# Attention of a graph network rewritten: plain f32 q and k, scores as four 32-row tiles into four PSUM banks, units of four heads

## What was changed

In both attention layers q and k stay unsplit f32. A matmul takes the 32 rows of one head; the four heads of one chunk of 128 features lie in four row tiles of the array and write to four banks. The 12 stacking DMAs per graph, `parts` and `stacks` are gone. The loop runs over units of four heads, 96 of them over the 32 graphs: scores of unit u+1, transposes of u-1, mix of u-2, q and k of u+2. All other PSUM results go in a fixed order through four shared banks, each with one semaphore for filled and one for emptied. In `l2` the reciprocals of the sums are now spread and transposed, and weigh the mixed result in its transposed form, in place of transposing it forth and back; the bias `sbias` is made on ACT there instead of DVE. One copy of transposed probabilities in twelve moves from ACT to DVE. The small memsets of `gate` are gone.

```diff
-        parts = sb("parts", [P, CT, 4, NODES], F32R)
...
-
-        stacks = [sb(f"stacks{n}", [P, PER_TILE, CT, 2, NODES], F32R) for n in range(2)]
...
+        qk_sb = [sb(f"qk{n}", [P, 2, NODES]) for n in range(2)]
...
-        neg_scores = sb("neg_scores", [P, 2 * PER_TILE, RT, NODES])
-        probs = sb("probs", [P, 4, RT, NODES])
-        probs_t = sb("probs_t", [P, 2 * PER_TILE, RT, NODES])
+        neg_scores = [sb(f"neg_scores{n}", [P, PER_TILE, RT, NODES]) for n in range(2)]
+        probs = [sb(f"probs{n}", [P, PER_TILE, RT, NODES]) for n in range(2)]
+        probs_t = [sb(f"probs_t{n}", [P, PER_TILE, RT, NODES]) for n in range(2)]
...
-        s_ps = [ps(f"s_ps{n}", [P, RT, NODES]) for n in range(2)]
-        t_ps = [ps(f"t_ps{n}", [P, RT, NODES]) for n in range(2)]
-        o_ps = ps("o_ps", [P, 512])
-        c_ps = ps("c_ps", [P, 512])
-        f_ps = [ps(f"f_ps{n}", [P, 512]) for n in range(2)]
-        a_ps = [c_ps, f_ps[0]]
+        s_ps = [ps(f"s_ps{n}", [P, RT, NODES]) for n in range(PER_TILE)]
+        m_ps = [ps(f"m_ps{n}", [P, 512]) for n in range(4)]
...
+        def live(u):
+
+            return 0 <= u < units
+
+        def bank_fills():
+
+
+            order = [("ht", 0, 0), ("ht", 0, 1), ("q", 0), ("k", 0), ("q", 1), ("k", 1), ("v", 0, 0), ("v", 0, 1)]
+            for u in range(units + after):
+                b, g = u // CT, u % CT
+                turned = [[("t", u - 1, n)] if live(u - 1) else [] for n in range(PER_TILE)]
+                q, k = ([(name, u + 2)] if live(u + 2) else [] for name in "qk")
+                order += turned[0]
+                if g == 0:
+                    order += [("ht", b + 1, 0), ("ht", b + 1, 1)] if b + 1 < graphs else []
+                else:
+                    order += q
+                order += [("o", u - 2)] if live(u - 2) else []
+                order += turned[1]
+                if g == 0:
+                    order += q + turned[2] + k + turned[3]
+                    order += [("y", b - 2, 1)] if not masked and b > 1 else []
+                else:
+                    order += k + turned[2]
+                    order += [("inv", b - 1, 0)] if not masked and g == 1 and b > 0 else []
+                    order += [("v", b + 1, g - 1)] if b + 1 < graphs else []
+                    order += turned[3]
+                    if b > 0 and g == 1:
+                        order += [("turn", b - 1, t) for t in range(RT)] if masked else [("inv", b - 1, 1),
+                                                                                       ("inv", b - 1, 2)]
+                    if b > 0 and g == 2 and not masked:
+                        order += [("y", b - 1, 0)]
+            return {use: (n % 4, n // 4) for n, use in enumerate(order)}
...
+        def wait_free(eng, *use):
+
+            assert use == next(in_turn), use
+            bank, before = fills[use]
+            wait(eng, emptied[bank], before)
+            return m_ps[bank], filled[bank]
+
+        def wait_filled(eng, *use):
+
+            bank, before = fills[use]
+            eng.wait_ge(filled[bank], before + 1)
+            return m_ps[bank], emptied[bank]
+
+        def wait_stored(eng, *use):
+
+            bank, before = fills[use]
+            eng.wait_ge(emptied[bank], before + 1)
...
+        def turned_on_act(u, n):
+
+            return n == 1 or (n == 3 and u % CT != 1)
...
-            def stack(b, parity):
-
-                wait(sp, scores_ready, HEADS * (b - 1))
-                sp.wait_ge(qk_split, 6 * b + 6)
-                for place in range(PER_TILE):
-                    rows_of = parts[HD * place:HD * (place + 1)]
-                    for n, part in enumerate((slice(1, 3),
-                                              slice(1, 4, 2),
-                                              slice(0, 3, 2))):
-                        sp.dma_start(stacks[parity][HD * n:HD * (n + 1), place].bitcast(F32),
-                                     rows_of[:, :, part].bitcast(F32)).then_inc(stacked[place], 16)
...
-            def split_qk(b, i):
-                if i == 0:
-                    for place in range(PER_TILE):
...
-                to, bank = parts[:, t, 1 + n], f_ps[n][:, 0:NODES]
...
+            def store_qk(u, n):
+                if not live(u):
+                    return
+                wait(act, scores_ready, u - 1)
+                bank, freed = wait_filled(act, "qk"[n], u)
+                to = qk_sb[u % 2][:, n]
                 if masked:
-                    nc.scalar.activation(to, bank, ACT.Identity, bias=qk_bias_sb[:, n, t:t + 1],
...
                 else:
-                    nc.scalar.copy(to, bank).then_inc(qk_hi_made, 1)
...
+            def make_sbias(b):
+                handover.wait_loaded(act, layer, adj_loaded, b)
+                wait(act, scores_read, CT * heads_per * (b - 1))
+                nc.scalar.mul(sbias[b % 2][:], adj_sb[:], 1.0 / scale).then_inc(sbias_made, 1)
...
+            def store_pt(u, n):
+                if not live(u) or not turned_on_act(u, n):
...
+                bank, freed = wait_filled(act, "t", u, n)
+                if live(u - 2):
+                    wait_filled(act, "o", u - 2)
+                nc.scalar.copy(probs_t[u % 2][:, n].rearrange("p k n -> p (k n)"), bank[:]).then_inc(freed, 1)
...
+            def spread_inv(b):
+                act.wait_ge(inv_made, b + 1)
+                if b > 0:
+                    wait_filled(act, "inv", b - 1, 2)
+                nc.scalar.copy(inv_wide[:], inv[:].rearrange("p h t -> p t h").unsqueeze(3)
+                               .to_broadcast([P, RT, HEADS, HD])).then_inc(inv_spread, 1)
+
+            def split_att(b, g):
+                act.wait_ge(att_made, CT * b + g + 1)
+                nc.scalar.copy(att_t_hi[:, g], m_ps[fills["inv", b, g][0]][:, 0:NODES]).then_inc(at_hi_made, 1)
...
-                split_att(graphs - 1)
+            for n in range(PER_TILE - 1):
+                exponentials(0, n)
+            for u in range(units + after):
+                b, g = u // CT, u % CT
+                exponentials(u, 3)
+                if g == 0 and b + 1 < graphs:
+                    split_ht(b + 1)
...
+                if g == 2 and b + 2 < graphs:
+                    normalise(b + 2)
+                if g == 1 and not masked and b > 0:
+                    spread_inv(b - 1)
+                if g == 0 and not masked and b + 1 < graphs:
+                    make_sbias(b + 1)
+                store_mix(u - 2)
+                exponentials(u + 1, 0)
+                store_pt(u - 1, 1)
+                if g == 0:
+                    store_qk(u + 2, 0)
+                exponentials(u + 1, 1)
+                store_qk(u + 2, 1)
+                if g == 1 and not masked and b > 0:
+                    split_att(b - 1, 0)
+                exponentials(u + 1, 2)
+                store_pt(u - 1, 3)
+                if g == 1 and not masked and b > 0:
+                    split_att(b - 1, 1)
...
-                nc.vector.memset(gate[:, HEADS:], 0.0)
...
-            def split_qk(b, i):
-                t, n = i // 2, i % 2
-                dve.wait_ge(qk_hi_made, 6 * b + i + 1)
-                to, bank = parts[:, t, 3 * n], f_ps[n][:, 0:NODES]
-                high = parts[:, t, 1 + n].bitcast(F32)
+                    bank, freed = wait_filled(dve, "ht", b, n)
...
+            def read_scores(u, n):
+
+                if not live(u):
+                    return
+                b, head = u // CT, u % CT * PER_TILE + n
+                dve.wait_ge(scores_ready, u + 1)
+                dve.wait_ge(sbias_made, b + 1)
+                wait(dve, exp_made, heads_per * (u - 2) + 2 * n + 2)
+                if not masked:
+                    wait(dve, fold_steps, folds * (u - 1))
+                    if head == 0:
+                        wait(dve, keep_steps, 4 * (b - 1))
+                for t in range(RT):
+                    nc.vector.tensor_tensor_reduce(neg_scores[u % 2][:, n, t], s_ps[n][:, t], sbias[b % 2][:, t],
+                                                   -scale, LARGE, ALU.add, ALU.min,
+                                                   neg_max[b % 2][:, head, t:t + 1]).then_inc(scores_read, 1)
...
-                nc.vector.memset(gate[:, s:s + 1], 0.0)
-                for t in range(RT):
-                    nc.vector.tensor_tensor_reduce(neg_scores[:, ring(parity, s), t], s_ps[s % 2][:, t],
-                                                   sbias[parity][:, t], -scale, LARGE, ALU.add, ALU.min,
-                                                   neg_max[parity][:, s, t:t + 1]).then_inc(scores_read, 1)
...
+            def weigh_att(b, g):
+
+                bank, _ = wait_filled(dve, "inv", b, g)
+                wait_stored(dve, "o", CT * b + g)
+                nc.vector.tensor_tensor(bank[:, 0:NODES], bank[:, 0:NODES], att_t[:, g],
+                                        ALU.mult).then_inc(att_made, 1)
+
+            def split_att(b, g):
```

(236 more changed lines are left out.)

377 lines of the change are left out of this document (109 added, 268 removed).

## The program it belongs to

```python
h = relu(layernorm(x))
# L1, masked by the adjacency
q, k, v = (split_heads(h @ W + b) for W, b in ((Wq, bq), (Wk, bk), (Wv, bv)))
scores = einsum('bhqd,bhkd->bhqk', q, k) / sqrt(32)
scores = where(adj > 0, scores + beta * adj, -9e15)
x = x + einsum('bhqk,bhkd->bhqd', softmax(scores), v)      # heads joined again
# L2, biased by the adjacency, with an output projection
a = einsum('bnhd,bmhd->bhnm', q, k) * 384 ** -0.5 + adj
a = nan_to_num(softmax(where(all(a == 0, -1), -inf, a)))
x = x + (einsum('bhnm,bmhd->bnhd', a, v) @ Wo.T + bo)
```

## The kernel as it stood

| | |
|---|---|
| median of 3 runs | 3528.3 us (3523.89 to 3529.17) |
| the profiled execution | 3525.78 us, span 3524.0 us |
| PE busy | 3233.2 us (92%) |
| PE weight loads busy | 2973.6 us (84%) |
| DVE busy | 2673.6 us (76%) |
| ACT busy | 1975.4 us (56%) |
| POOL busy | 1990.2 us (56%) |
| DMAs `l_stacks<-l_parts` | 768 of 192 KB, 4.2 us to landing |

### Its profile

One profiled execution on the slowest core, in us unless ns is written; L12 is line 12 of the kernel. 1 busy time (PEld: TensorE's weight loads), 2 busy tenths in 40 slices (PEclk: granted clock), 3 DMA queues, 4 the chain that ended last, 5 costly groups with the idle time before them and its releaser, 6 DMA issues. The chain is left out here.

```text
span 3524.0 us, 71658 instructions
## 1 busy us (share of the span) xinstructions
PE 3233.2 (92%) x23424; PEld 2973.6 (84%) x23424; DVE 2673.6 (76%) x9457; ACT 1975.4 (56%) x5745; POOL 1990.2 (56%) x2207
## 2 busy tenths in 40 slices
PE   7999997889888988799999999996999998999998
PEld 7999996777777777688888888885999997999998
DVE  6888885777776777577777777775888887677776
ACT  3444444777777777676677666664444443333333
POOL 4666664222322232177777777775666666566666
PEclk9999998999999999899999999998999999999999
DMA  3232224665666566555555555553112122232322
GB/s 116 83 99 83 83 95 115 138 142 131 142 145 149 131 143 149 139 122 131 131 131 131 131 131 130 125 125 105 60 61 72 61 72 64 69 99 83 99 83 89
DMA packets 310338, 386.76 MB, mean 110 GB/s; under 512 B 22992, under 2 KB 285392, under 8 KB 309968
## 3 DMA queue, kind: packets, MB, share of 16 engines
q1 hardware_dynamic: 309968, 382.17, 42.5%
HBM read 168.17 MB, written 62.91 MB: 66 GB/s over the span
## 5 line engine op out<-in xcount | busy, mean ns | idle before, releaser
L1078 ACT ACTIVATE l_probs<-l_neg_scores,l_neg_max 128x256 f32<-128x256 f32 x1536 | 769.9, 505 | 136.5 <-DVE l_neg_max L1199 135.4
L1199 DVE CUSTOM_DVE_ANT_0 l_neg_scores<-l_s_ps,l_sbias 128x256 f32<-128x256 f32 x1536 | 589.5, 421 | 8.0 <-issue 7.8
L1358 PE MATMUL l_t_ps<-l_ident,l_probs 128*128 128x128 f32 x3072 | 472.2, 276 | 19.8 <-ACT l_probs L1078 13.0
L944 POOL TENSOR_SCALAR l_var<-l_mv 128x2 f32<-128x2 f32 x64 | 16.3, 255 | 715.4 <-DVE l_mv L1154 715.4
L1358 PEld LDWEIGHTS l_t_ps<-l_ident,l_probs 128*128 128x128 f32 x3072 | 358.3, 141 | 35.6 <-ACT l_probs L1078 24.6
L1348 PE MATMUL l_s_ps<-l_stacks 96*128 96x256 f32 x1536 | 335.1, 300 | 15.8 <-DMA l_stacks<-l_parts 13.2
L973 POOL TENSOR_TENSOR l_fold<-l_fold 128x512 f32<-128x512 f32 (+2 forms) x576 | 316.9, 550 | 45.1
L1329 PE MATMUL l_f_ps<-l_ht_hi,l_w_hi 128*128 128x256 f32 x1152 | 240.8, 319 | 77.8 <-DVE l_parts L1170 59.3
L1078 ACT ACTIVATION_READ_ACCUMULATOR l_probs<-l_neg_scores,l_neg_max 128x1 f32 x1536 | 294.4, 192 | 0.0
L1329 PEld LDWEIGHTS l_f_ps<-l_ht_hi,l_w_hi 128*128 128x128 f32 x1152 | 167.2, 196 | 139.0 <-DVE l_parts L1170 79.2
L1348 PEld LDWEIGHTS l_s_ps<-l_stacks 96*128 96x128 f32 x1536 | 247.0, 193 | 30.2 <-DMA l_stacks<-l_parts 23.4
(11 more groups left out here) (273 smaller groups left out, 9535.8 us busy)
## 6 DMA issues: line engine op xcount, KB each, us to landing
l_stacks<-l_parts SPq DMA_DIRECT2D x768, 192.0 KB, 4.2
graph_adj<-in_adj SPq DMA_DIRECT2D x160, 256.0 KB, 4.4
x<-graph_out SPq DMA_DIRECT2D x96, 384.0 KB, 4.4
graph_x<-x SPq DMA_DIRECT2D x96, 384.0 KB, 5.1
l_res<-x SPq DMA_DIRECT2D x64, 384.0 KB, 5.1
graph_x<-in_x SPq DMA_DIRECT2D x32, 384.0 KB, 4.5
l_res<-in_x SPq DMA_DIRECT2D x32, 384.0 KB, 3.9
h<-graph_out SPq DMA_DIRECT2D x32, 384.0 KB, 2.8
```

What stands on the lines that cost most here:

```text
L1078: nc.scalar.activation(probs[:, s % 4, t], neg_scores[:, ring(parity, s), t], ACT.Exp, bias=neg_max[parity][:, s, t:t + 1], scale=-1.0, ac ...
L1199: nc.vector.tensor_tensor_reduce(neg_scores[:, ring(parity, s), t], s_ps[s % 2][:, t], sbias[parity][:, t], -scale, LARGE, ALU.add, ALU.mi ...
L1358: done = nc.tensor.transpose(t_ps[s % 2][:, k, t * P:(t + 1) * P], probs[:, s % 4, t, k * P:(k + 1) * P], ident[:])
```

## Forecast, written ahead of the run

PE was taken to bound both attention layers; savings of 4.1 us (`l1`) and 3.7 us (`l2`) per graph, times 32 graphs, make 249 us, giving 3279 us, 8 in 10 between 3185 and 3400 us.

## On the chip

Faster: a run takes 6.4% less time than it did.

The changed kernel takes 3302.45 us (median, 3301.4 to 3305.02) against 3528.74 us before: ratio 0.9362, 95% interval 0.9345 to 0.9378, 226 us less.

The account below looks back on a forecast made before the run.

Parts of the forecast that it names:

- PE bounds both layers: Both attention layers: a graph takes 27.3 and 30.0 us, of which PE is busy for 24.2 and 27.9 us.
- ACT and POOL lie close beneath PE's new time and cap the gain: Attention layers: ACT and POOL stay near 20.5 and 22 us per graph, limiting the gain.
- The score matmuls become cheaper: Scores on PE: 2.3 us per graph instead of 5.3 (`l1`) and 5.1 (`l2`), saving 3.0 and 2.8 us.
- The waits for stacking and splits: PE in `l1`: of 2.3 us waiting per graph for splitting q, k and h, half goes, 1.1 us.
- Six transposes less in `l2`: PE in `l2`: six transposes of 157 ns go, saving 0.9 us per graph.
- The strongest way to end slower: Scores on PE: row tiles do not overlap, 9.2 us per graph, ending near 3720 us; chance of slower 0.10.
- Four shared banks take waits away: PE in `l1`: four shared banks and no stacking remove half the waiting, 1.1 us per graph.

## Afterwards

### Why the direction and the size were right, and the sum behind them was not

The change saves 226 us of 3529, and the main cause is a wait that it took away: 109 us come from the end of the stacking DMAs alone. In the masked attention layer (`l1`; `l2` is the one with the output projection) the single buffer of q and k parts was held until 12 DMAs had read it. Once per graph ACT stood idle 3.3 to 3.7 us for them, DVE behind ACT, and PE about 2 us behind DVE; after nine of 28 such pauses TensorE's granted clock also stood at 0.50 (1.2 GHz) for 3.4 us. The kernel before with only the stacking removed and `parts` doubled took 3420.0 us, with 3.18 of the 3.72 us per graph that this layer gained. Leaving out the split of q and k as well took 3377.8 us, another 42 us, all in `l2`. By the timelines, DVE, free of six subtractions per graph, finishes its other work sooner there, so that PE waits less for it at the end of a graph (1.06 of 1.42 us per graph), and the projection of v no longer waits for the last split (0.29 us). The last 75 us, to 3302.5 us, come from what is left, which no run took apart: order of work, shared banks and the transposed weighing together.

Step by step:

- **PE bounds both layers, and its idle time is part of the gain.** Right. PE was idle for 3.0 and 2.1 us per graph before and is for 0.5 after.
- **ACT and POOL lie close beneath PE's new time and cap the gain.** Not seen. In the changed kernel PE is busy for 98% of both layers, ACT for 84 and 80% and, in `l2`, POOL for 82%.
- **The score matmuls become cheaper, from 5.3 (`l1`) and 5.1 us (`l2`) per graph to 2.3, worth 3.0 and 2.8 us.** This step failed; it carried 186 of the 249 us of the sum. The changed kernel with its score matmuls back in the old form (fp32r, contraction 96, one instruction each) took 3298.9 us against 3302.5 us, no more than with the new form. Two errors made it. The price was a group's busy time over its count, and that counts time in which the matmuls overlap their neighbours: a pair of old score matmuls had 0.44 us of busy time, but PE started its next work 0.25 to 0.32 us after the pair. And an f32 matmul is two instructions, so that 48 and not 24 had to be priced at the 67 ns of the nearest row. From start to next start, a unit's scores take 1.06 us in the old form and 1.07 us in the new one.
- **The waits for stacking and splits are worth 1.1 us in `l1` and nothing in `l2`.** Right in kind, far too small: 3.2 us in `l1` for the stacking and 1.4 us in `l2` for the split. The row of PE's projections showed 2.3 us per graph of waiting, and half of it was taken; the 1.9 us that were for the split of q and k all went with the stacking alone. And the row understated them: a pause with 1.7 us of idle time put the next start off by 1.9 us, and the half clock behind some pauses cost about 0.5 us per graph more (an estimate: nine times half of 3.4 us over 28 graphs). Without stacking the granted clock was 1.00 (2.4 GHz) through the stretch, against 0.98 before. In `l2` PE had no wait for the split in its row; what the split cost there lay mostly in waits for other work of DVE.
- **Six transposes less in `l2`, 0.9 us.** Not shown as a gain. Made again in the changed kernel, they cost nothing (3300.2 us), because a PE wait of 0.5 us for DVE absorbs them. In the order of before their worth was not measured; there PE's next start came 0.60 us after the first of the six, and not 0.94 us.
- **The strongest way to end slower: row tiles might not overlap, near 3720 us.** They do. With full rows in place of tiles the same matmuls took 3769.4 us in all, 3.56 us per unit instead of 1.07. Tiles were needed to let unsplit f32 q and k cost no more than the stacked form; they were not the gain.
- **Four shared banks take waits away.** Right in that the new order needs them: with three the kernel took 3436.9 us. Which waits of the kernel before they took away, no run shows.

So the forecast of 3279 us came near 3302 us by luck in its parts: the overstated matmul term (5.8 us per graph over both layers, measured near zero) and the understated waits (1.1 us in the sum; 4.6 us measured for stacking and split) mostly cancelled, with 2.1 us per graph from the rest of the change against 0.9 in the sum.

The remaining 75 us are open in part: 0.5 us per graph in `l1` and 1.55 in `l2`. In the kernel before, PE's output projection in `l2`, which has one bank, waited twice per graph (waits of 1900 to 2200 us):

```profile
PE l_c_ps L1406 <- DVE l_att_t_lo L1235: 8.3, 10, 0.9
...
PE l_c_ps L1406 <- DVE graph_out L1245: 5.4, 10, 0.5
```

The second wait was already gone without the split. The first was left (1800 to 2100 us of the kernel before without stacking and split):

```profile
PE l_c_ps L1382 <- DVE l_att_t_lo L1215: 10.0, 11, 0.9
```

It is 0.9 us per graph and does not appear in the changed kernel, where the two output tiles stand far apart in the order and take their banks by turns. That fits a part of the 1.55 us by which `l2` shrank beyond the split; no run isolated it from the transposes, the banks and the new order.

The Trainium skill, in "Perfetto Trace Analysis", section "Identifying the Most-Contended Engine", says that matmul busy time is not a good measure of how close TensorE is to its roofline, because pipelined instructions look smaller in the trace. As a price for one group of matmuls it was no good measure here either, but it erred the other way: 0.44 us of busy time for a pair that held PE for 0.25 to 0.32 us.

The Trainium skill's page "TensorE: Matmul & The Clock Gate", section "Measured speedup vs the span model", gives a speedup of 3.07 times for four row tiles of contraction 32 and 512 columns. With full rows against row tiles this kernel shows 3.3 times, for f32 and 256 columns.

### What to carry to other kernels

Price a matmul on a pipelined PE from its start to the start of what follows, and count instructions in the trace, not calls in the program; busy time over count overstated this one by half. A single buffer that a DMA still reads can stop three engines in a chain, and the wait shows on the engine that writes the buffer long before PE's own row tells its size: take the stacking or a second buffer as the first suspect. A wait also costs more than the idle time in its row, through later starts and a lower granted clock behind it. Where one order of shared banks feeds all copies, try one bank less: it tells whether the last bank is slack, and not what the banks gained over another layout.

### What was not expected of the hardware

With full rows, an f32 matmul of 128 x 128 weights and 256 columns is two instructions of 222 ns each, 444 ns; three fp32r matmuls of the same shape take 0.36 us from start to next start, 120 ns each. In four row tiles the sixteen f32 instructions of a unit take 67 ns each, so that f32 scores of four heads cost what eight fp32r matmuls of 96 rows do, 1.07 against 1.06 us.

In the kernel before, a pause of PE of 1.8 to 2.5 us was at times followed by 3.4 us at a granted clock of 0.50 (1.2 GHz), nine times in 28 graphs of `l1`; with the pause gone, no such stretch was left there.
